# A four-layer mixed kernel: attention through PSUM and by chunk, and a first image in smaller pieces

**Trace summary.** The page is one execution under the profiler, slowest core; times in us unless marked ns, Lnnn a source line. Parts: engine busy times, 40 slices in busy tenths (PEclk is TensorE's granted clock), DMA queues, the critical chain, the costliest instruction groups (busy, mean ns, idle before and its releaser), DMA issues.

```text
span 24620.5 us, 134478 instructions
## 1 busy us (share of the span) xinstructions
PE 8167.7 (33%) x29640; PEld 5684.0 (23%) x29640; DVE 13057.5 (53%) x14494; ACT 3646.7 (15%) x7029; POOL 17750.1 (72%) x18468
## 2 busy tenths in 40 slices
PE   3002142531434224342334414353143422433144
PEld 2001121321323122231223212132132312312023
DVE  5434554457534675347644486445753467534544
ACT  1000000113001220013101130011300122000214
POOL 4777777777777777777777777777777777777720
PEclk6555566665766557665666656666576655655566
DMA  2222222232222222232222322223222222222211
GB/s 83 66 73 80 65 79 78 82 92 81 76 80 87 85 81 78 77 93 78 79 81 77 96 72 82 79 81 94 79 76 80 87 85 79 70 65 79 67 55 38
DMA packets 1066501, 1916.65 MB, mean 78 GB/s; under 512 B 329201, under 2 KB 568049, under 8 KB 1066098
## 3 DMA queue, kind: packets, MB, share of 16 engines
q0 software_dynamic: 591360, 1213.34, 18.3%
q1 hardware_dynamic: 474738, 699.17, 8.5%
HBM read 1587.18 MB, written 324.01 MB: 78 GB/s over the span
## 4 chain that ended last, share of the span: by engine, by line
POOL 72%; issue 24%; PE 2%; DVE 1%; ACT 1%; DMA 0%; POOLq 0%; SPq 0%; ACTq 0%; DVEq 0%
POOL gath L660 72%; PE psP L886 1%; PE psF L886 1%; PE psM L886 0%; ACT wx L806 0%; DMA big<-in_embT,r 0%; ACT R L711 0%; PE psO L886 0%; DVE r L1200 0%; DVE big L1192 0%; DVE m L1197 0%; DVE wx L1327 0%; DVE samp L1529 0%; PE psM L952 0%; POOLq L657 0%
## 5 line engine op out<-in xcount | busy, mean ns | idle before, releaser
L660 POOL DMA_INDIRECT gath<-table,win x18432 | 17719.7, 961 | 5834.3 <-issue 5834.3
L1522 DVE TENSOR_TENSOR gath<-gath,psW 128x4608 f32<-128x4608 f32 x512 | 2532.7, 4947 | 6655.5 <-DMA gath<-table,win 6655.5
L1529 DVE TENSOR_REDUCE samp<-gath 128x128 f32<-128x4608 f32 x512 | 4066.0, 7941 | 3.2
L874 ACT ACTIVATE sT<-psS 128x256 f32<-128x256 f32 x256 | 98.3, 384 | 10160.9 <-PE psS L1102 10160.9
L806 ACT ACTIVATE wx<-big,nb,x1c 128x1024 f32<-128x1024 f32 x1024 | 1259.6, 1231 | 2047.3 <-DVE dn L1327 2020.8
L1327 DVE CUSTOM_DVE_ANT_0 wx<-wx,big 128x1024 f32<-128x1024 f32 x1024 | 1244.4, 1224 | 431.3 <-ACT wx L806 382.5
L886 PE MATMUL psF<-w_in,stg 128*128 128x256 f32 x4352 | 1293.5, 465 | 268.3 <-ACT stg L838 246.6
L1102 PE MATMUL psS<-cst,samp 128*128 128x128 f32 x512 | 145.5, 378 | 3468.5 <-DVE samp L1529 3468.2
L886 PE MATMUL psP<-wx,R 128*128 128x256 f32 x3072 | 1197.1, 547 | 152.4 <-ACT R L711 139.2
L886 PEld LDWEIGHTS psF<-w_in,stg 128*128 128x128 f32 x4352 | 1025.5, 240 | 527.6 <-issue 298.8
L886 PE MATMUL psM<-big 128*128 128x128 f32 x7168 | 1025.1, 311 | 147.5 <-DVE big L1219 147.5
(11 more groups left out here) (186 smaller groups left out, 13354.0 us busy)
## 6 DMA issues: line engine op xcount, KB each, us to landing
gath<-table,win POOLq DMA_INDIRECT x18432
xp<-x SPq DMA_DIRECT2D x384, 512.0 KB, 4.2
table<-R SPq DMA_DIRECT2D x238, 512.0 KB
x<-xp SPq DMA_DIRECT2D x128, 512.0 KB, 2.9
R<-in_xT SPq DMA_DIRECT2D x112, 512.0 KB, 5.1
sampling<-wout SPq DMA_DIRECT2D x64, 720.0 KB, 3.6
win<-sampling SPq DMA_DIRECT2D x256, 180.0 KB, 2.4
xr<-in_xT SPq DMA_DIRECT2D x256, 128.0 KB, 2.3
```

The lines of the kernel that those rows point to most:

```text
L660: pool.indirect_dma_start(gath[:, slot, k, :], None, table[:, :], bass.IndirectOffsetOnAxis(ap=win[:, slot, k:k + 1].bitcast(U32), axis=0))\
L1522: dve.tensor_tensor(quads, quads, wps[:, 4 * j * HK:4 * (j + 1) * HK].unsqueeze(2) .broadcast_to([P, HK * 4, GC]), ALU.mult).then_inc(S["c ...
L1529: return dve.tensor_reduce(samp[:, j * P:(j + 1) * P].rearrange("p (g c) -> p g c", g=G // 2), gath[:, slot, j * HK:(j + 1) * HK, :].rearr ...
```

**Starting point.**

| | us |
|---|---|
| time, median of 3 runs (24611.29 to 24625.52) | 24613.7 |
| profiled execution, its own time | 24622.36 |
| its span | 24620.5 |
| front, up to the first gather | 218.0 |
| sampling, first to last of 18432 gathers | 218.0 to 23554.5 |
| last image: rest of sampling, codes by rows, maximum of k, most of qkv | 23554.5 to 24190 |
| last image: end of qkv, out, most of pre | 24190 to 24360 |
| last image: att, 32 tiles of about 8.0 | 24360 to 24620.5 |
| a gather that starts between 20081.28 and 20086.27, five of them, each | 0.94 to 0.95 |
| GpSimd busy in the span | 17750.1 (72%) |
| VectorE busy in the span | 13057.5 (53%) |
| TensorE matmul busy in the span | 8167.7 (33%) |
| ScalarE busy in the span | 3646.7 (15%) |

**Task.**

```python
x = x + L0(gn(x))   # deformable 3x3 convolution
x = x + L1(gn(x))   # nearest of 1024 codes, replaced by the code
x = x + L2(gn(x))   # linear attention, 8 heads of 32
x = x + L3(gn(x))   # gate by a softmax over all pixels

# L0: offsets and masks come from a depthwise 3x3 convolution, layer norm, gelu, and a projection;
# each pixel then samples x_proj = gn(x) @ w_in at 9 points for each of 8 groups, 4 corners a point
# L1: dis = |x|^2 + |e|^2 - 2 x @ e;  out = e[argmin(dis)]
# L2: q = softmax(q, over its 32 channels) * 32**-0.5;  k = softmax(k, over pixels)
#     context = k^T v;  out = (q @ context) @ w_out
# L3, for one image of n = 4096 pixels
x0, x1, x2 = xf @ w1 + b1, xf @ w2 + b2, xf @ w3 + b3
sm = softmax(x0[:, None] * x1[None, :], axis=0)
out = sigmoid(x2 @ sm)[:, None] * xf
```

**Patch.** Attention (L3) is done in PSUM and by chunks of 512 pixels. Each tile takes eight pieces of 512; ScalarE writes the exponentials to PSUM and VectorE's product has PSUM as one source and target. Sums and gates are computed once for four tiles. The gate is put on a diagonal, spread over all partitions by one matmul with ones, multiplied into the normalised chunk and added to the chunk of x in place; a chunk is stored whole with channels on partitions, so the tile's transposes and the copy go, and the host reorders the axes of the output. In pre, x1 comes from one matmul with a broadcast weight and a masked product and reduction instead of one-column matmuls, and the weights of x0 and x2 are broadcast views instead of stored matrices. In qkv, k and v share one matmul of 512 columns, v carries a column of ones, and the context adds up in PSUM over all tiles instead of in SBUF on VectorE; ctx_end transposes it. In the first front, statistics come ahead of the wait for the constants, the norms of the codes behind the table, the affine step goes chunk by chunk (two, then one ahead of each table entry), and the convolution's nine taps go one by one between entries. Buffers are shared anew.

```diff
-        wx = sb("wx", [P, 2048])
+        wx = sb("wx", [P, CH * 3 * C])
...
-        ex = wx[:, :].rearrange("p (s n) -> p s n", s=2)
...
-        w13 = sb("w13", [P, 2, CH, P])
...
-        wout = sb("wout", [P, QT, NW])
+        wout = wx[:, 0:QT * NW].rearrange("p (q n) -> p q n", q=QT)
...
-        ke, vv = R3[:, C:2 * C], R3[:, 2 * C:3 * C]
+        ke = R3[:, C:2 * C]
+        vv = sb("vv", [P, CH, P + 1])
...
+        dg4 = M[:, :, :].rearrange("p h n -> p (h n)").rearrange("p (q n) -> p q n", q=QT)
...
-                do("first_apply")
-                pieces = [("ln_" + k, 0, 0, True) for k in "abcde"]
+                for c in range(2):
+                    do("first_apply", c)
+                pieces = [("ln_a", 0, 0, True, k) for k in range(K2)]
+                pieces += [("ln_" + k, 0, 0, True) for k in "bcde"]
                 pieces += [("offsets_in", n, n, 0) for n in range(2)] + [("weights_up", 0, 0, 0)]
                 pieces += [()] * (len(pieces) % 2)
                 for e, piece in enumerate(pieces):
-                    table(0, e, e // 2, e % 2, 0, first=True)
+                    if e + 2 < CHUNKS:
+                        do("first_apply", e + 2)
+                    table(0, e, e // 2, e % 2, 0, first=True, applied=min(CHUNKS, e + 2))
                     if piece:
                         do(*piece)
                 with eng.Fori(len(pieces) // 2, ENTRIES // 2) as i:
                     for slot in range(2):
                         table(0, i * 2 + slot, i, slot, 0, first=True)
+                do("codes")
...
                 ld(emb, t["emb"].rearrange("(h p) k -> p h k", p=P))
+
+            def codes():
                 sp.wait_ge(S["setup_act"], 2)
                 sp.dma_start(e2_d, e2row).then_inc(S["e2st"], 16)
                 sp.wait_ge(S["e2st"], 16)
...
             def att_b(pi, s, q, par, i):
-                m = (pi * CHUNKS + s) * QT + q
-                sp.wait_ge(S["a_out"], m + 2)
-                sp.dma_start(out[at(pi, 1), at(s * CHUNK + q * P), :].rearrange("b p c -> p (b c)"), outt)\
-                    .then_inc(S["outst"], 16)
-                sp.wait_ge(S["outst"], (m + 1) * 16)
-                sp.sem_inc(S["out_free"], 1)
+                if q < QT - 1:
+                    return
+                c = pi * CHUNKS + s
+                sp.wait_ge(S["a_out"], c + 2)
+                hold(sp)
+                sp.dma_start(halves(out, pi, s * CHUNK, CHUNK), xp[:, par, :, :]).then_inc(S["outst"], 16)
+                sp.wait_ge(S["outst"], (c + 1) * 16)
+                sp.sem_inc(S["xp_rel"], 1)
...
             def setup():
                 credit(act, "scalar")
                 act.wait_ge(S["in_parts"], LOADS)
+                act.wait_ge(S["setup_dve"], SETUP_DVE)
+
+            def codes():
                 act.activation(sc, emb, ACT.Square).then_inc(S["setup_act"], 1)
                 act.wait_ge(S["setup_pe"], 1)
                 act.activation(e2row, psPf[0:1, :], ACT.Copy).then_inc(S["setup_act"], 1)
-                act.wait_ge(S["setup_dve"], SETUP_DVE)
...
@@ -797,31 +807,31 @@
                 m = (pi * CHUNKS + s) * QT + q
                 if q == 0:
                     act.wait_ge(S[f"xp{par}"], (pi * 24 + 20 + i + 1) * 16)
-                affine(lambda h: gt[:, h, :], lambda h: xp[:, par, h, q * P:(q + 1) * P], "P")\
-                    .then_inc(S["a_gt"], 1)
+                    act.wait_ge(S["a_out"], pi * CHUNKS + s + 1)
+                    affine(lambda h: gn[:, h, :], lambda h: xp[:, par, h, :], "P").then_inc(S["a_gn"], 1)
                 act.wait_ge(S["x_own"], (pi + 1) * X_STEPS)
-                for j in range(4):
-                    act.wait_ge(S["a_ttr"], m * 4 + j + 1)
+                for j in range(CHUNKS):
+                    act.wait_ge(S["a_ttr"], m * CHUNKS + j + 1)
                     hold(act)
-                    act.activation(ex[:, j % 2, :], x02[:, 0, j * 1024:(j + 1) * 1024], ACT.Exp,
+                    act.activation(psP[:, j % 2, :], x02[:, 0, j * CHUNK:(j + 1) * CHUNK], ACT.Exp,
                                    bias=nb[:, 2, at(s * QT + q, 1)], scale=x1c[:, at(s * QT + q, 1)],
-                                   accum_out=dn[:, 0, j:j + 1]).then_inc(S["a_x"], 1)
-
-            def att_b(pi, s, q, par, i):
-                m = (pi * CHUNKS + s) * QT + q
-                act.wait_ge(S["a_tr"], m + 1)
-                act.activation(xs, psP[:, 1, 0:C], ACT.Copy).then_inc(S["a_xs"], 1)
-                act.wait_ge(S["a_feat"], m + 1)
-                act.activation(gex[:, :], feat[:, :], ACT.Exp, scale=-1.0).then_inc(S["a_gex"], 1)
-
-            def first_apply():
-                act.wait_ge(S["nF_done"], 1)
-                act.wait_ge(S["f_loadA"], CHUNKS * 16)
-                hold(act)
-                with act.Fori(0, CHUNKS) as c:
-                    affine(lambda h: pad[:, h, at(c * ROWS + 1, ROWS), 1:W + 1],
-                           lambda h: img0[:, h, at(c * CHUNK, CHUNK)].rearrange("p (r c) -> p r c", c=W), "F")\
-                        .then_inc(S["f_applied"], 1)
+                                   accum_out=dn[:, q, 0, j:j + 1]).then_inc(S["a_x"], 1)
+                if q == QT - 1:
+                    act.wait_ge(S["a_feat"], pi * CHUNKS + s + 1)
+                    act.activation(gex[:, :], feat[:, :], ACT.Exp, scale=-1.0).then_inc(S["a_gex"], 1)
+
+            def ctx_end(pi):
+                act.wait_ge(S["m_tr"], pi + 1)
+                act.activation(cmT, psO[:, 0:C].rearrange("p (h n) -> p h n", h=CH), ACT.Copy)\
+                    .then_inc(S["m_ev"], 1)
+
+            def first_apply(c):
+                if c == 0:
+                    act.wait_ge(S["nF_done"], 1)
+                    act.wait_ge(S["f_loadA"], CHUNKS * 16)
+                affine(lambda h: pad[:, h, c * ROWS + 1:(c + 1) * ROWS + 1, 1:W + 1],
+                       lambda h: img0[:, h, c * CHUNK:(c + 1) * CHUNK].rearrange("p (r c) -> p r c", c=W), "F")\
+                    .then_inc(S["f_applied"], 1)
...
-            def table_a(fi, et, half, slot, odd):
+            def table_a(fi, et, half, slot, odd, applied=CHUNKS):
                 e = fi * ENTRIES + et
-                act.wait_ge(S["f_applied"], (fi + 1) * CHUNKS + 1)
+                act.wait_ge(S["f_applied"], fi * CHUNKS + (applied + 1))
                 act.wait_ge(S["tab_mm"], e * 2 + 1)
...
             def setup():
                 credit(pe, "tensor")
+                pe.wait_ge(S["in_parts"], LOADS)
+                pe.wait_ge(S["setup_dve"], SETUP_DVE)
+
+            def codes():
                 pe.wait_ge(S["setup_act"], 1)
+                pe.wait_ge(S["w_done"], 1)
                 for nh in range(2):
                     ins = over_h(psP[0:1, nh, :], lambda h: const("mhalf"), lambda h: sc[:, h, nh * 512:nh * 512 + 512])
                 ins.then_inc(S["setup_pe"], 1)
-                pe.wait_ge(S["setup_dve"], SETUP_DVE)
                 pe.wait_ge(S["setup_act"], 2)
...
                 ins.then_inc(S["km_row"], 1)
+                pe.wait_ge(S["km_rowc"], pi + 1)
+                mm(psM[:, 0:CH * (P + 1)], kmrow[0:1, C:C + P], cst[0:1, 0:CH * (P + 1)], True, False)
...
-                over_h(psP[:, 1, 0:C], lambda h: gt[:, h, :], lambda h: w_qkv[:, h, C:2 * C], more=True)
-                mm(psP[:, 1, 0:C], ones_m[0:1, :], kmrow[0:1, :], False, True)
-                over_h(psP[:, 1, C:2 * C], lambda h: gt[:, h, :], lambda h: w_qkv[:, h, 2 * C:3 * C])
+                over_h(psP[:, 1, :], lambda h: gt[:, h, :], lambda h: w_qkv[:, h, C:3 * C], more=True)
+                mm(psP[:, 1, :], ones_m[0:1, :], kmrow[0:1, :], False, True)
                 over_h(psP[:, 0, 0:C], lambda h: gt[:, h, :], lambda h: w_qkv[:, h, 0:C])\
                     .then_inc(S["q_mm"], 1)
...
             def qkv_c(pi, s, q, par):
                 m = (pi * CHUNKS + s) * QT + q
                 pe.wait_ge(S["q_ev"], m + 2)
-                pe.wait_ge(S["q_acc"], m + 1)
                 for h in range(CH):
-                    a, k = h * (P + 1), slice(h * P, (h + 1) * P)
-                    mm(psM[:, a:a + P], vv[:, k], ke[:, k])
-                    ins = mm(psM[:, a + P:a + P + 1], ke[:, k], ones_m[:, 0:1])
+                    ins = mm(psM[:, h * (P + 1):(h + 1) * (P + 1)], ke[:, h * P:(h + 1) * P], vv[:, h, :], False, False)
                 ins.then_inc(S["q_ctx"], 1)
                 if q + 1 < QT:
                     project(pi, s, q + 1)
-                pe.wait_ge(S["q_n"], m + 1)
+                pe.wait_ge(S["q_n"], m + 2)
                 pe.wait_ge(S["q_T"], m + 1)
                 for h in range(CH):
                     ins = pe.transpose(psO[:, h * P:(h + 1) * P], qn[:, h * P:(h + 1) * P], ident)
                 ins.then_inc(S["q_tr"], 1)
 
             def ctx_end(pi):
-                pe.wait_ge(S["m_own"], pi * 2 + 2)
+                mm(psM[:, 0:CH * (P + 1)], kmrow[0:1, C:C + P], cst[0:1, 0:CH * (P + 1)], False, True)\
```

(179 more changed lines are left out.)

3 lines of the change are left out of this document (2 added, 1 removed).

**Forecast.** GpSimd's queue of gathers was taken to bound the kernel from 218 to 23554 us, with a front before and the last image as tail. Sum: 24614 - 130 (sampling) - 31 (front) + 37 (tail) = 24490 us, range 24410 to 24570.

**Outcome.** The kernel needs nearly the same time, 0.31% less.

The changed kernel took 24534.6 us (median of 8 runs, 24526.0 to 24547.0), the kernel before 24612.5 us (8 runs): ratio 0.9969, 95% interval 0.996 to 0.9978. That is 78 us less. The profiled execution after took 24547.0 us with a span of 24545.2 us.

A forecast was written before the change was run, and what follows sets the result against it.

The forecast's parts named there:

- Attention's product makes the gathers longer by about 160 us in all: Sampling part: attention's product with all operands in SBUF stretches gathers, about 18 + 6 x 24 = 160 us; most should go.
- The gate's product and the chunk's sum with SBUF operands give back about 30 us: Sampling part: one added gate product and chunk sum, 56 times each, perhaps 0.5 us a pair: +30 us.
- The sampling part, forecast at -130: Stretch bounded by GpSimd's gathers: most of 160 us saved, 30 us given back, -130 us in all.
- The front gains 31 us: Front before the first gather: earlier statistics about -10, fewer chunks normalised ahead -7, spread convolution taps -14; -31 us.
- Statistics and the affine step by chunk: Front: statistics no longer wait for constants, about -10 us; three chunks instead of eight normalised before the first table entry, -7.
- Spreading the convolution: Front: the convolution's nine taps, 10.7 us for the last eight in one block, spread under TensorE's time, -14 us.
- The last image's q, k, v stage stays about the same: Tail, last image alone: the q, k, v stage was expected to stay about the same, with no term in the sum.
- The last image's attention grows by 18 us: Tail: pieces at about 0.82 us save 46 us over 32 tiles; the gate in series costs about 8 us x 8: +18.
- the 8.0 of the sum: Tail: the time in us assumed for an attention tile before the change, against 6.6 us after it.
- Pre, the stage that computes x0, x1 and x2, grows by 15 us, context and store by 4: Tail: masked product and longer reduction add 1.5 to 2 us a chunk, +15; context's transposes and larger last store, +4.
- 37 were forecast: Tail, the last image alone: attention +18, pre +15, context and store +4, together +37 us.

The follow-up runs named there:

- run 162: Not a run number: 162 us is the sampling part's gain in the kernel before with only attention's exponentials and product moved to PSUM; 24502.0 us, ratio 0.9953.

**Why the prediction was right about the direction and the main gain, and wrong about the last image.**

The forecast was 24490 us, between 24410 and 24570; 24534.6 were measured. The main cause of the gain is where attention's product takes its operands. GpSimd's gathers set the time from about 0.2 to 23.5 ms, the sampling part, and before the change the 1056 gathers beside attention's product, which multiplied two SBUF operands, took 1.12 us on average instead of 0.94. With the exponentials and the product in PSUM none of the 1369 gathers beside it took over 0.961 us, and the 18432 gathers together took 137.7 us less. The kernel before with this move alone had a sampling part 162 us shorter and took 24502.0 us against 24614.9 us for the kernel before on the same chip; the changed kernel with the product back in SBUF had one 224 us longer than the changed kernel's and took 24740.2 us. So without this move the change is slower than the kernel before.

What the chip does here is told by the kernel whose product reads two SBUF inputs and writes PSUM: its sampling part was 182 us longer than the changed kernel's. So reading two inputs is enough. The Trainium skill, in "SBUF — State Buffer", section "Who interferes with whom", says that a VectorE instruction with two SBUF inputs contends with a GpSimd instruction that reads SBUF, because the second input comes through a read interface that both share. By that rule the move to PSUM had to free the gathers, which take their indices from SBUF, and the trace agrees: 0.942 us a gather beside products from PSUM alone. The same section infers that a tensor-tensor instruction takes only the read interface of that pair, while the making of descriptors needs the write interface. These indexed gathers were delayed all the same, one to 1.99 us beside the sum of two SBUF inputs, which fits the rule on reads; whether it is the reading of the indices that waits was not tried.

Point by point:

- *Attention's product makes the gathers longer by about 160 us in all, read from stages with and without attention.* Right: with the move alone the sampling part shrank by 162 us.
- *The gate's product and the chunk's sum with SBUF operands give back about 30 us.* Right only for the net: the changed kernel's sampling part is 24 us longer than with the product's move alone. Counted gather by gather, the sum alone costs more: the 61 gathers beside it took 50.3 us in sum above 0.944 us each, the 55 beside the gate's product 3.5 us, and 48 of those 55 were already under way when it began. The other gathers were lengthened about 31 us less than with the move alone, for a reason that was not followed, so that the net fits is in part luck. The sampling part, forecast at -130, was -138.
- *The front gains 31 us.* 24.5 measured. Statistics and the affine step by chunk gave what was forecast: the first table entry starts 16.7 us earlier (17 forecast). Spreading the convolution gave 7.8 us instead of 14. The nine taps did hide, with entries 3.45 us apart. But the offsets' steps behind the convolution still hold up the table, and their weights reached PSUM at 124.6 us where it had been 121.9, so part of the head start was lost again.
- *The last image's q, k, v stage stays about the same.* This step failed: +19 us between the two profiles. The prediction gave this stage no term and no reason for it. Since k and v now share one matmul of 512 columns instead of two of 256, the row of maxima, added by a matmul of its own, also grew to 512 columns. In the trace its matmuls took 50.3 us where they had taken 31.5. With k and v apart again and the row at 256 columns they took 29.9 us, and the stage 278.6 us instead of 314.8; a granted clock of 0.74 instead of 0.65 goes with the rest. The clock also blurs the 19 us: with the stage's code unchanged, it took 304.5 us at 0.68 instead of 314.8 at 0.65, and in the form of the kernel before 287.2 us at 0.70 instead of 295.6 at 0.67. So the wider row is shown as a cost, its share of the 19 us is not, and whether the context's sum in PSUM and the extra waits cost something stays open.
- *The last image's attention grows by 18 us.* This term was mis-sized: +44.5 us. A piece of 512 was taken at 0.82 us. Two exponentials did follow each other after 0.82 us, but the next came only after 1.01, so the pair of engines needed 0.915 us (1.83 us for two): with two buffers an exponential waits for an earlier product, which took 0.70 us and another 0.14 for reading its sum. Over 256 pieces that is 24 us. The end of a chunk took 9.1 us instead of 8, which makes 9 us over eight chunks; against that, a tile of the kernel before took 8.2 us and not the 8.0 of the sum. PSUM as ScalarE's target is not to blame: with the exponentials in SBUF and the product's target in PSUM the stage took 309.8 us, with both in SBUF 302.4, so the product's target is worth some 7 us of it.
- *Pre, the stage that computes x0, x1 and x2, grows by 15 us, context and store by 4.* Pre grew by 10.6; context and store were not measured apart. Not in the sum at all were 9.5 us right behind the last gather. There the attention of image 6 now ends with a whole chunk's gate in series instead of a tile's; but with the product's move alone, which keeps the gate by tile, that stretch was already 4.8 us longer, so at most half of the 9.5 is the gate's, and the rest is open.

In sum the sampling part and the front gave 162 us where 161 were forecast; that this fits so closely is luck, for one gave 8 us more and the other 6.5 less. The last image took back 87 us where 37 were forecast, and that accounts for the miss between 24490 and 24534.6 us.

**What to carry to other kernels.**

Where GpSimd issues indexed gathers back to back, look at every VectorE instruction beside it for two inputs in SBUF, and put one of them in PSUM; a busy VectorE as such cost the gathers nothing, and neither did a sum or product of two SBUF inputs where the gather had begun first. Price a stretch by windows with and without the suspect beside it: here that gave 160 us and the run 162. In a part that runs alone and serially, cutting pieces in half pays each fixed cost twice, and widening one matmul widens what is added to it: count those before calling such a rewrite neutral.

**What was not expected of the hardware.**

ScalarE's exponential of 512 elements with its sum took 0.773 us into PSUM and 0.806 us into SBUF. The read of VectorE's accumulator behind the product took 0.141 us with operands in PSUM and 0.083 us in SBUF, so PSUM moved time from one engine to the other. The 54 gathers that were already under way when a chunk's sum or a gate's product began, both with two SBUF inputs, took 0.94 to 0.95 us; the 62 that began during one took 1.01 to 1.99. How much such an instruction costs the gathers thus hangs on when it begins, and not only on how long it is.
